# Turning a softmax kernel's row maxima: TensorE matmul and one copy against VectorE 32x32 block transposes and small transfers

**Profile.** The page is one execution under the profiler, slowest core; times in us unless marked ns, Lnnn a source line. Parts: engine busy times, 40 slices in busy tenths (PEclk is TensorE's granted clock), DMA queues, the critical chain, the costliest instruction groups (busy, mean ns, idle before and its releaser), DMA issues.

```text
span 868.8 us, 15126 instructions
## 1 busy us (share of the span) xinstructions
PE 841.6 (97%) x5431; PEld 501.0 (58%) x5431; DVE 529.2 (61%) x687; ACT 450.6 (52%) x585; POOL 568.7 (65%) x299
## 2 busy tenths in 40 slices
PE   5899999999999999999999999999999999999897
PEld 3565575566556646666565656666566656666442
DVE  5686666566366647666466646666466646666422
ACT  5456474555455535555455525555455525555440
POOL 4636685377477757776477747776577747776565
PEclk9999999999999999999999999999999999999999
DMA  8000000000000000000000000000000000000000
GB/s 242 2 1 1 26 1 2 1 14 27 2 14 14 1 25 13 2 13 25 1 13 13 1 25 13 1 13 25 1 13 13 1 25 13 1 14 2 2 26 12
DMA packets 28492, 14.22 MB, mean 16 GB/s; under 512 B 11155, under 2 KB 26033, under 8 KB 28465
## 3 DMA queue, kind: packets, MB, share of 16 engines
q1 hardware_dynamic: 28416, 13.84, 5.5%
q10 hardware_dynamic: 48, 0.02, 0.0%
HBM read 6.83 MB, written 2.10 MB: 10 GB/s over the span
## 4 chain that ended last, share of the span: by engine, by line
PE 90%; DVE 3%; ACT 2%; POOL 2%; issue 1%; DMA 1%; ACTq 0%; POOLq 0%; DVEq 0%
PE st L879 20%; PE misc L895 13%; PE pv L895 12%; PE st L812 9%; PE mx L860 8%; PE st L887 6%; PE mx L921 6%; PE st L914 3%; PE misc L795 2%; PE pv L812 2%; PE misc L812 2%; DVE NM L597 1%; PE pv L795 1%; ACT probs L426 1%; PE mx L795 1%
## 5 line engine op out<-in xcount | busy, mean ns | idle before, releaser
L597 DVE TENSOR_REDUCE NM<-mx 128x2 f32<-128x1024 f32 x256 | 313.9, 1226 | 179.9 <-PE mx L860 179.8
L426 ACT ACTIVATE probs<-st 128x1024 f32<-128x1024 f32 x256 | 256.7, 1027 | 75.9 <-PE st L887 68.4
L309 POOL TENSOR_TENSOR PSUMK<-probs 128x1024 f32<-128x1024 f32 x64 | 153.6, 2400 | 193.3 <-ACT probs L426 193.3
L315 POOL TENSOR_TENSOR PSUMK<-PSUMK,probs 128x1024 f32<-128x1024 f32 x64 | 153.0, 2390 | 6.1
L322 POOL TENSOR_TENSOR PSUMK<-PSUMK,probs 128x1024 f32<-128x1024 f32 x64 | 152.7, 2386 | 6.1
L895 PE MATMUL misc<-probs,VALL 128*64 128x512 f32 x512 | 126.3, 599 | 2.2 <-DVE DL L562 1.8
L895 PE MATMUL pv<-probs,VALL 128*64 128x512 f32 x512 | 124.9, 608 | 0.2 <-DVE RES L568 0.2
L860 PE MATMUL mx<-KH,QH 64*128 64x512 f32 x512 | 107.7, 413 | 6.1 <-DVE NM L597 5.4
L879 PE MATMUL st<-QH,KH 64*128 64x512 f32 x512 | 105.5, 405 | 0.6 <-ACT probs L426 0.6
L879 PE MATMUL st<-QL,KH 64*128 64x512 f32 x512 | 102.0, 392 | 0.0
L879 PE MATMUL st<-QH,KL 64*128 64x512 f32 x512 | 101.8, 390 | 0.0
(11 more groups left out here) (183 smaller groups left out, 1220.9 us busy)
## 6 DMA issues: line engine op xcount, KB each, us to landing
XSH<-XH SPq DMA_DIRECT2D x8, 256.0 KB, 2.4
XSL<-XL SPq DMA_DIRECT2D x8, 256.0 KB, 2.4
RES<-in_L_attn_data_dram SPq DMA_DIRECT2D x8, 256.0 KB, 2.8
out_dram<-RES SPq DMA_DIRECT2D x8, 256.0 KB, 2.3
RX<-R SPq DMA_DIRECT2D x112, 2.0 KB, 1.7
probs<-in_L_attn_W_qkv_dram SPq DMA_DIRECT2D x3, 512.0 KB, 6.3
AT<-in_L_attn_data_dram SPq DMA_DIRECT2D x2, 512.0 KB, 7.4
MROW<-TM SPq DMA_DIRECT2D x62, 4.0 KB
```

The source lines that it names most:

```text
L309: nc.gpsimd.tensor_tensor(PSUMK[:, s % 2, :, :], e[:, :, 0, :], e[:, :, 1, :], ALU.add).then_inc(sum_part, 1)
L315: nc.gpsimd.tensor_tensor(PSUMK[:, s % 2, :, :], PSUMK[:, s % 2, :, :], probs[:, s % 2, :, 2, :], ALU.add).then_inc(sum_part, 1)
L426: nc.scalar.activation(probs[:, s % 2, :, u, :], st[:, u % 2, :, :], ACT.Exp, scale=SCALE).then_inc(exp_done, 1)
L597: nc.vector.tensor_reduce(NM[:, 0:4 * TB].rearrange("p (h a b) -> p h a b", h=2, a=2)[:, :, s % 2, b], mx[:, :, :], AX.X, ALU.max, negate= ...
```

**Starting point.**

| what | value |
|---|---|
| median of three timed runs | 871.48 us |
| the profiled execution, its own time | 870.61 us |
| the profiled execution, its span | 868.8 us |
| TensorE matmul busy | 841.6 us, 97% |
| VectorE busy | 529.2 us, 61% |
| ScalarE busy | 450.6 us, 52% |
| GpSimd busy | 568.7 us, 65% |
| chain that ended last, TensorE's share | 90% |
| mean granted TensorE clock | 0.995 of full speed |

**Computes.**

```python
qkv = data @ W_qkv + b_qkv                       # data: 8 x 512 x 128, DIM = 16 * 64
scores = jnp.einsum('nqhd,nkhd->nhqk', q, k)
attention = jax.nn.softmax(scores / jnp.sqrt(jnp.float32(HD)), axis=3)
out = jnp.einsum('nhql,nlhd->nqhd', attention, v).reshape(n, l, DIM)
return out @ W_out + b_out
```

**Modification.** Per pair instead of per stretch, VectorE turns the 32 columns of `NM` that belong to the pair in blocks of 32x32 (one `transpose` of 128x32) into `TT`, and SyncE places the result in `MROW` with four transfers of 8 rows by 32, one for each group of 32 queries. `MROW` is doubled to hold four pairs. The matmul with the identity, the copy out of `mx`, and all waits on them go; `MROW` gets a semaphore for even and one for odd pairs.

```diff
-        MROW = sb("MROW", [P, 2, L], f32r)
+        MROW = sb("MROW", [P, 2, 2, L], f32r)
...
-        NM = sb("NM", [P, HD])
-        TM = sb("TM", [4 * TB, P])
+        NM = sb("NM", [P, 2, 32])
+        TT = sb("TT", [P, 2, 32])
...
-        def placed(n, j):
+        def placed(n, s):
 
-            return (STRETCHES * n + j + 1) * 32
+            return (STRETCHES * n + s // 2 + 1) * 64
...
-            def place_max(n, j):
+            def place_max(t, s):
 
-                sp.wait_ge(tm_done, STRETCHES * n + j + 1)
+                sp.wait_ge(tt_done, t + 1)
+                wait(sp, st_done, 4 * t - 8 - 4 * (s % 2))
                 sp.sem_inc(passed_sp, 1)
-                for h in range(2):
-                    sp.dma_start(MROW[AUX[h], :, :].bitcast(f32).rearrange("p a (b j) -> p (a b) j", j=P),
-                                 TM[2 * TB * h:2 * TB * h + 2 * TB, :]).then_inc(d_m, 16)
...
+                to = MROW[0:HD + 1:HD, s // 2 % 2, s % 2, :].bitcast(f32).rearrange("p (b g i) -> p b g i", b=TB, g=4)
+                for g in range(4):
+                    of = 32 * g
+                    sp.dma_start(to[:, :, g, :], TT[of:of + 2 * TB, s % 2, :]).then_inc(d_m[s % 2], 16)
...
-            def maxima(t, s, b, turned=0):
+            def maxima(t, s, b):
 
-                wait(dve, max_turned, turned)
+                if b == 0:
+                    wait(dve, tt_done, t - 1)
                 dve.wait_ge(mx_done, 4 * t + b + 1)
-                nc.vector.tensor_reduce(NM[:, 0:4 * TB].rearrange("p (h a b) -> p h a b", h=2, a=2)[:, :, s % 2, b],
+                nc.vector.tensor_reduce(NM[:, s % 2, 0:2 * TB].rearrange("p (h b) -> p h b", h=2)[:, :, b],
                                         mx[:, :, :], AX.X, ALU.max, negate=True).then_inc(red_done, 1)
 
-            def take_max(count):
+            def turn_max(n, t, s):
 
-                dve.wait_ge(max_turned, count + 1)
-                wait(dve, d_m, 32 * count)
-                nc.vector.tensor_copy(TM[:, :], mx[0:4 * TB, 0, 0:P]).then_inc(tm_done, 1)
+                dve.wait_ge(red_done, 4 * t + 4)
+                wait(dve, d_m[s % 2], placed(n, s) - 64)
+                nc.vector.transpose(TT[:, s % 2, :], NM[:, s % 2, :]).then_inc(tt_done, 1)
...
                     elif coming:
-                        maxima(t + 2, s + 2, 0, STRETCHES * n + j + 1)
-                        for b in range(1, TB):
+                        for b in range(TB):
                             maxima(t + 2, s + 2, b)
+                        turn_max(n, t + 2, s + 2)
...
                     if coming:
                         maxima(t + 3, s + 3, 3)
+                        turn_max(n, t + 3, s + 3)
...
-                    if not first and j != 1 and coming:
-                        take_max(STRETCHES * n + j + 1)
...
-                    if first or j == 1:
-                        take_max(STRETCHES * n + j + 1)
                     if first:
                         update(s + 1)
...
-            def turn_max(t):
-
-                pe.wait_ge(red_done, 4 * t + 8)
-                nc.tensor.matmul(mx[0:HD, 0, 0:P], NM[:, :], ident[:, :], start=True, stop=True).then_inc(max_turned, 1)
...
-                        elif u == 0 and s % 2 == 0:
-                            pe.wait_ge(d_m, placed(n, s // 2))
+                        if u == 0:
+                            pe.wait_ge(d_m[s % 2], placed(n, s))
...
                     elif coming:
-                        pe.wait_ge(tm_done, STRETCHES * n + j + 1)
                         if first:
                             wait(pe, den_used, t)
...
                     if coming:
                         if first:
                             pe.wait_ge(xl_done, min(s + 3, N))
-                        turn_max(t + 2)
                     values(n, t, s, (2, 3))
...
                         values(n, t + 1, s + 1, (0, 1))
-                        pe.wait_ge(tm_done, STRETCHES * n + j + 2)
                         sums(t + 1, s + 1, mx[:, 0, :])
```

More of the change, by code:

```diff
@@ L125, in build_block @@
         gw_tr, gw_raw, gw_hi, gw_lo = sem("gw_tr"), sem("gw_raw"), sem("gw_hi"), sem("gw_lo")
-        first_turned, first_tm, d_first = sem("first_turned"), sem("first_tm"), sem("d_first")
         bn_part, bn_done, std_done, rstd_done, xn_done, xt_done, xh_done, xl_done = (
@@ L142, in build_block @@
             sem("pv_evac"), sem("o_evac"))
-        q_lo, k_lo, red_done, max_turned, tm_done, den_used, r16_done, rd_done, out_done = (
-            sem("q_lo"), sem("k_lo"), sem("red_done"), sem("max_turned"), sem("tm_done"), sem("den_used"), sem("r16_done"),
+        q_lo, k_lo, red_done, tt_done, den_used, r16_done, rd_done, out_done = (
+            sem("q_lo"), sem("k_lo"), sem("red_done"), sem("tt_done"), sem("den_used"), sem("r16_done"),
             sem("rd_done"), sem("out_done"))
         sum_part, sum_done, norm_done, last_norm = sem("sum_part"), sem("sum_done"), sem("norm_done"), sem("last_norm")
-        d_m, d_r = sem("d_m"), sem("d_r")
+        d_m, d_r = [sem("d_m_even"), sem("d_m_odd")], sem("d_r")
         four_done, four_turned, four_inverted = sem("four_done"), sem("four_turned"), sem("four_inverted")
@@ L202, in spread_divisors @@
                                      R4[HD * a + of:HD * a + of + count, :]).then_inc(d_r, 16)
-            def place_max(n, j):
-                sp.wait_ge(tm_done, STRETCHES * n + j + 1)
+            def place_max(t, s):
+                sp.wait_ge(tt_done, t + 1)
+                wait(sp, st_done, 4 * t - 8 - 4 * (s % 2))
                 sp.sem_inc(passed_sp, 1)
-                for h in range(2):
-                    sp.dma_start(MROW[AUX[h], :, :].bitcast(f32).rearrange("p a (b j) -> p (a b) j", j=P),
-                                 TM[2 * TB * h:2 * TB * h + 2 * TB, :]).then_inc(d_m, 16)
[L212 to L216, removed]
+                to = MROW[0:HD + 1:HD, s // 2 % 2, s % 2, :].bitcast(f32).rearrange("p (b g i) -> p b g i", b=TB, g=4)
+                for g in range(4):
+                    of = 32 * g
+                    sp.dma_start(to[:, :, g, :], TT[of:of + 2 * TB, s % 2, :]).then_inc(d_m[s % 2], 16)
             stage_x(0)
             sp.wait_ge(pads_set, 4)
-            place_first(0, first_tm, d_first)
-            place_first(1, tm_done, d_m)
+            place_max(0, 0)
+            place_max(1, 1)
             def step(n, first, last):
@@ L229, in step @@
                         sp.dma_start(RES[:, :, :], data_t[:, n - 1, :, :]).then_inc(d_res, 16)
+                    if not (last and j == 3):
+                        place_max(8 * n + 2 * j + 2, 2 * j + 2)
                     if j == 1 and not last:
@@ L236, in step @@
                     if not (last and j == 3):
-                        place_max(n, j + 1)
+                        place_max(8 * n + 2 * j + 3, 2 * j + 3)
                     if j == 2 and not first:
@@ L262, in _ @@
             pool.wait_ge(pads_set, 2)
-            nc.gpsimd.memset(NM[:, :], 0.0).then_inc(pads_nm, 1)
+            nc.gpsimd.memset(NM[:, :, :], 0.0).then_inc(pads_nm, 1)
             for h in range(2):
@@ L657, in _ @@
             moments(2)
+            dve.wait_ge(pads_nm, 1)
             maxima(0, 0, 0)
@@ L664, in _ @@
             maxima(0, 0, 3)
+            turn_max(0, 0, 0)
             dve.wait_ge(bias_fold, 1)
             nc.vector.tensor_tensor(bfin[:, :], pv[:, 0:1], bcol[:, B_OUT:B_OUT + 1], ALU.add).then_inc(bias_fin, 1)
-            dve.wait_ge(first_turned, 1)
-            nc.vector.tensor_copy(TM[:, :], mx[0:4 * TB, 0, 0:P]).then_inc(first_tm, 1)
             lo_k(1, 1, first_k[1])
@@ L678, in _ @@
             maxima(1, 1, 3)
+            turn_max(0, 1, 1)
             lo_k(2, 2, first_k[2])
-            dve.wait_ge(d_first, 32)
-            take_max(0)
             spread(3, (2, 3))
@@ L690, in step @@
                     if first and j == 0:
-                        maxima(2, 2, 0, 1)
+                        maxima(2, 2, 0)
                         lo_q(3, 3, first_q[3])
@@ L709, in step @@
                         maxima(2, 2, 3)
+                        turn_max(0, 2, 2)
                         spread(5, (2, 3))
@@ L881, in scores @@
                     else:
-                        if u == 0 and isinstance(n, int) and n == 0 and s < 2:
-                            pe.wait_ge(d_m if s else d_first, 32)
-                        elif u == 0 and s % 2 == 0:
-                            pe.wait_ge(d_m, placed(n, s // 2))
+                        if u == 0:
+                            pe.wait_ge(d_m[s % 2], placed(n, s))
                         for h in range(2):
-                            last = nc.tensor.matmul(st[:, u % 2, h, :], ONEROW[OWN[h], :], MROW[OWN[h], s % 2, :],
+                            last = nc.tensor.matmul(st[:, u % 2, h, :], ONEROW[OWN[h], :], MROW[OWN[h], s // 2 % 2, s % 2, :],
                                                     start=False, stop=True)
@@ L936, in turn_gates @@
```

(8 more changed lines are left out.)

**Forecast.** TensorE bounds the kernel, busy 841.6 of 868.8 us. 5.5 us for turns, most of 1.8 us for `DL` and about 0.5 us at the start make 7.5 us less: 864.0 us, between 860.5 and 868.0.

**Outcome.** Faster: a run takes 1.3% less time than it did.

The kernel after takes 859.62 us (median of four runs, 856.77 to 861.35) where the kernel before took 871.5 us in the same comparison: a ratio of 0.9865, 95% interval 0.9836 to 0.9894. A second comparison gave 859.82 against 870.21 us, ratio 0.9883 (0.9866 to 0.9899). The change saves 10.4 to 11.9 us. The forecast was 7.5 us, and its lower bound of 860.5 us lies 0.9 us above the first median.

What follows compares the result with a forecast made beforehand.

Steps and rivals of the forecast that it cites:

- The price of a turn: TensorE's queue: a turn costs about 0.22 us, 33 make 7.3 us; counted as 5.5 us for part running beside `values`.
- The state update in the first batch: First batch: VectorE's update no longer stands behind the copy, so most of TensorE's 1.8 us wait for `DL` goes.
- The start: At the kernel's start: first score maxima no longer wait for the first copy, worth about 0.5 us.
- What was added: VectorE and transfer queue: 64 transposes, at most 273 ns each, fit between reduces; only the first batch may show a few tenths.

Runs made afterwards that it cites:

- second profile: The kernel after, unchanged, profiled again: median of four runs 859.82 us, a loop stretch 24.097 us.

**Why the prediction was wrong by 4 us, though its mechanism was right.**

The main cause of the outcome: TensorE bounds the kernel, and taking one narrow matmul per stretch (the turn, which multiplied the row maxima with the identity) out of its queue saves 0.216 us each time. The 24 stretches of the loop fell from 24.313 to 24.097 us, 5.2 us together. With such a matmul put back alone, with nobody waiting for it, a stretch took 24.307 us, and the kernel 866.0 us instead of 859.6 to 859.8. The rest of the 10.4 to 11.9 us are the nine turns outside the loop, and places there where VectorE, and behind it TensorE, stood still until TensorE had come to the turn. Where parts are compared below, they are those of two profiles, one of each kernel, with equally long stretches of low clock; the span fell by 10.8 us between them.

- **The price of a turn was cut without a reason in the rows.** The prediction read 0.22 us from the timeline and then counted 5.5 us for 33 turns, 0.167 us each, since part of a turn might run beside a matmul with the values that started at the same moment. The runs show no such gain. The matmuls with the values run two heads side by side on the two halves of the output partitions; a turn lengthens the work of one half by its own time, and what runs beside it on the other half does not shorten that. With two such matmuls, one on each half, a stretch took 24.323 us, hardly more than with one; with two on the same half it took 24.559 us, 0.46 us over the 24.097 and so twice the price. Taking 0.216 us for each of the 33 gives 7.1 us, 1.6 us more than the 5.5; for the nine outside the loop this price is an estimate (put back, the four of the first batch cost some 0.65 us and the three of the last 0.65 us). "TensorEngine Tiling (Array Packing)" of the Trainium skill says under Key Properties that tiles operate independently and can load weights and multiply in parallel; the trace agrees, with paired weight loads every 0.43 us and a second turn that cost 0.016 us a stretch.

- **The state update in the first batch was right.** VectorE's update of the recurrent state stood behind the copy, which waited for the turn, and TensorE waited 1.8 us in all for `DL`, the update's result. The prediction expected most of that to go, and all of it went. With turn and copy put back in that batch, the wait returned with 1.6 us; the batch took 2.5 us more than with the turns alone put back, so the copy held TensorE by more than this row shows, and how stays open.

- **The same thing in the last batch was overlooked.** In its third stretch the copy stood ahead of VectorE's divisors and of the last output rows. VectorE's timeline of the kernel before:

```profile
825.63 1.23 DVE L597 TENSOR_REDUCE NM<-mx 128x2 f32<-128x1024 f32 x1 [0.60 <-PE mx L860]
829.93 0.28 DVE L604 COPY TM<-mx 16x128 f32<-16x128 f32 x1 [3.08 <-PE mx L867]
830.14 1.28 DVE L629 STREAM_TRANSPOSE RD<-RX 128x512 f32<-128x512 f32 x2
831.36 0.64 DVE L643 TENSOR_TENSOR RES<-misc,RES 128x512 f32<-128x512 f32 x1
```

 After the change the same work follows its reduce at once:

```profile
814.88 1.23 DVE L595 TENSOR_REDUCE NM<-mx 128x2 f32<-128x1024 f32 x1 [0.89 <-PE mx L855]
816.14 0.21 DVE L602 STREAM_TRANSPOSE TT<-NM 128x32 f32<-128x32 f32 x1
816.28 1.26 DVE L627 STREAM_TRANSPOSE RD<-RX 128x512 f32<-128x512 f32 x2
817.47 0.65 DVE L641 TENSOR_TENSOR RES<-misc,RES 128x512 f32<-128x512 f32 x1
```

 VectorE idled 3.08 us for the turn, and TensorE then waited 0.4 us for the output rows, a row in its list of waits that is gone after the change:

```profile
PE misc L895 <- DVE RES L643: 0.4, 1, 0.4
```

 The last batch took 112.48 us before, 111.12 us after, and 111.77 us with the turns alone put back. So 0.65 of its 1.36 us are the three turns, and 0.71 us go with the copy and the waits on it. The copy was not put back in this place alone, and beyond the 0.4 us of the row it is not shown how it held TensorE.

- **The start was sized too small.** The prediction gave 0.5 us for the first score maxima's wait for the first copy, and left out that the second pair of heads has such a path too. With the matmul, the copy and TensorE's wait for it put back for the first pair, 0.65 us returned at an equal clock. With both paths put back, 1.28 us returned, of the 1.57 us between the profiles with the same, shorter low clock. What has the last 0.3 us stays open.

- **What was added costs nothing, as forecast.** The 64 transposes take 212 ns each, and doing all of them twice left the time at 859.5 us and a stretch at 24.102 us. No wait of TensorE names the transfers. "VectorE: DVE Perf Modes" of the Trainium skill has, under "The three transpose paths", that VectorE transposes 32x32 blocks independently; the kernel relies on it, with four transfers of 8 rows, one for each block, where it had two. The trace shows the time of the transposes and not how they lay out the blocks.

Together: 7.1 us for 33 turns, 1.8 for the first batch's update, 0.7 for the last batch, and some 0.9 of waiting at the start, which is the 1.3 us between the two profiles less two turns of 0.22. That makes 10.5 us beside the 10.8 us by which the span fell, where the prediction had 7.5. With these 10.5 us its sum would have given 861.0 us, just inside its range. The rest is its base, by chance as far as the runs show: it started from 871.48 us, the median of three runs, while in the three later comparisons, with 7 to 17 runs of the kernel before in each, that kernel took 869.98 to 870.61 us. From their middle, 870.2 us, the same sum gives 859.7 us, where the kernel after took 859.6 and 859.8 us.

**What to carry to other kernels.**

When a distance in the timeline of a full engine gives a price, take it whole; a discount for overlap needs a row that shows overlap. Here a single half-width matmul between half-width pairs cost its whole distance, 0.21 us of 0.22. When an operation goes that another engine waited for, look at each place in the program, the first and last rounds too, for the work that stood in the queue behind that wait. If a narrow operation must stay between such pairs, a second one for the other half can be nearly free: here it cost 0.016 us a stretch.

**What the runs showed of the hardware that was not expected.**

Granted clock of TensorE near the end, mean over the stretch from 808 to 834 us (columns: stretch, its length, busy time and instructions of PE, PEld, DVE, ACT, POOL, then the clock, the DMA share and GB/s). The kernel after, second profile:

```profile
808.00:834.00 26.00, 22.74 (x138) 11.12 (x136) 10.59 (x14) 11.01 (x12) 18.89 (x9) 0.93 0.08 22
```

The kernel after with the turn, VectorE's copy and TensorE's wait for it put back at the start for the first pair of heads:

```profile
808.00:834.00 26.00, 22.94 (x126) 10.63 (x126) 11.20 (x15) 9.93 (x11) 17.29 (x9) 0.87 0.07 20
```

The kernel after with this put back for the first two pairs of heads:

```profile
808.00:834.00 26.00, 22.75 (x145) 11.56 (x144) 10.59 (x14) 12.49 (x14) 20.32 (x10) 1.00 0.08 22
```

The last batch, which is the same in all three, ran with the granted clock at 0.50, that is 1.2 GHz, for 3.4 us, for 6.8 us or not at all, and from the divisors of the loop's last stretch to the end it took 111.1, 112.7 and 109.5 us. In all three TensorE had just waited twice for a reduce of VectorE, 1.32 us each; in two of them the clock fell in the second wait or just at its end, and in the third it did not fall. So the kernel with two waits more measured 858.09 us, below after: the end's clock is worth 1.6 us against the second profile of after. At the start it was low for 3.4 or 6.8 us, at a price of 1.0 us in the kernel before (26.99 against 27.97 us from the first score maxima to the first gate matmul) and 1.3 us in the kernel after (25.42 against 26.70 us), for the longer stretch against the shorter. Single profiles of kernels that differ by 1 or 2 us are to be compared part by part, with equal clocks.
